# Turning P, Z and the normed rows with transposing DMAs instead of TensorE

## The diff under test

All 464 transposes of 128x128 leave TensorE, with ScalarE's 58 copies and VectorE's 2 copies out of PSUM. SyncE issues DMAs with transpose instead: two per group of P (up to 128x512, straight into PT), two per tile of Z (into QZ), two per normed tile (128x2048, straight into XT). They stand in the same queue as the loads of x_own and the stores to sc_x1. A group's transpose is issued once its split is done and the products three groups back have freed its PT buffer. VectorE splits two groups of the next P before the row maximum where it split three. The last product of Z with the low halves and the last gate and up products of rows 0 to 511 now stand without transposes between them. The diff, cut to its core:

```diff
...
@@ -241,14 +227,17 @@
     s_wqa, s_wqr, s_wqh, s_wql = sem("wq_halved"), sem("wq_reduced"), sem("wq_hi"), sem("wq_lo")
     s_bk7, s_eh, s_el = sem("bank_summed"), sem("bank_hi"), sem("bank_lo")
     s_s, s_mx, s_ex, s_rr = sem("scores"), sem("max_ready"), sem("exp_done"), sem("rowsum_ready")
-    s_ph, s_t, s_ev, s_pv = sem("p_split"), sem("pz_transposed"), sem("pzt_copied"), sem("pv_matmul")
+    s_ph, s_pv = sem("p_split"), sem("pv_matmul")
     s_z, s_zh, s_zl = sem("z_scaled"), sem("z_hi"), sem("z_lo")
     s_pj = [sem(f"proj_in{p}") for p in range(4)]
     s_psh, s_psl = sem("proj_hi"), sem("proj_lo")
     s_xo = [sem(f"xo_in{p}") for p in range(2)]
     s_pm, s_ra, s_var, s_sd, s_rstd = sem("out_matmul"), sem("out_added"), sem("var_ready"), sem("std_ready"), sem("rstd_ready")
     s_nh, s_n1, s_nl = sem("xn_hi"), sem("xn_done"), sem("xn_lo")
-    s_xt, s_xte, s_xtv = sem("xn_transposed"), sem("xt_copied"), sem("xt7_copied")
+    s_pt = [sem(f"p_turned{p}") for p in range(3)]
+    s_zd = sem("z_turned")
+    s_th = [sem(f"xn_hi_turned{p}") for p in range(2)]
+    s_tl = [sem(f"xn_lo_turned{p}") for p in range(2)]
     s_x1o = [sem(f"x1_out{p}") for p in range(2)]
     s_fo = [sem(f"f_out{p}") for p in range(2)]
     s_f0 = sem("f0_in")
@@ -300,16 +289,38 @@
         for i in range(2):
             e.dma_start(out=MSK[i][:], in_=masks[i]).then_inc(s_msk, 16)
 
-        e.wait_ge(s_psl, 4)
-        e.dma_start(out=XO[1][:], in_=x_own[0]).then_inc(s_xo[1], 16)
-        e.wait_ge(s_t, TURN["p", 7, 3] + 1)
+        for n in range(len(GROUPS) + 2):
+            if n < len(GROUPS):
+                q, g = GROUPS[n]
+                w = GW[q][g]
+                e.wait_ge(s_ph, n + 1)
+                if n >= 3:
+                    e.wait_ge(s_pv, n - 2)
+                for k, src in enumerate((PHh[q % 2], PLl[q % 2])):
+                    e.dma_start(out=PT[n % 3][:, k * w:(k + 1) * w].rearrange("p (j c) -> p j c", c=128),
+                                in_=src[:, g * 512:g * 512 + w], transpose=True).then_inc(s_pt[n % 3], 16)
+            if n >= 2 and last_group(n - 2):
+                z_turn(e, GROUPS[n - 2][0])
+            if n == 12:
+
+                e.wait_ge(s_psl, 4)
+                e.dma_start(out=XO[1][:], in_=x_own[0]).then_inc(s_xo[1], 16)
+
+        turned(e, 7, 3)
         e.dma_start(out=XO[0][:], in_=x_own[1]).then_inc(s_xo[0], 16)
         for t in range(NQ):
             if t + 2 < NQ:
                 e.wait_ge(s_ra, 4 * (t + 1))
                 e.dma_start(out=XO[(t + 1) % 2][:], in_=x_own[t + 2]).then_inc(s_xo[(t + 1) % 2], 16)
+
+            e.wait_ge(s_nh, t + 1)
+            e.dma_start(out=XT[t // 4][:, t % 4, 0], in_=XNH[t % 2][:], transpose=True).then_inc(s_th[t % 2], 16)
             e.wait_ge(s_n1, t + 1)
-            e.dma_start(out=sc_x1[t], in_=R[t % 2][:]).then_inc(s_x1o[t % 2], 16)
+            if t < 7:
+                e.dma_start(out=sc_x1[t], in_=R[t % 2][:]).then_inc(s_x1o[t % 2], 16)
+            e.wait_ge(s_nl, t + 1)
+            e.dma_start(out=XT[t // 4][:, t % 4, 1], in_=XNL[t % 2][:], transpose=True).then_inc(s_tl[t % 2], 16)
+        e.dma_start(out=sc_x1[7], in_=R[1][:]).then_inc(s_x1o[1], 16)
         for (i, h), m in SPILL.items():
             e.wait_ge(s_fl, 2 * i + h + 1)
             e.dma_start(out=sc_f[h, i], in_=FO[m % 2][:]).then_inc(s_fo[m % 2], 16)
@@ -347,6 +358,18 @@
                 e.dma_start(out=WDL[dk - 62][:], in_=sc_d[dk - 26]).then_inc(s_wl3, 16)
         y_out(e, 1)
         e.wait_ge(s_yo, 16 * 11)
+
+    def z_turn(e, q):
+        e.wait_ge(s_zl, q + 1)
+        for hl, src in enumerate((ZH, ZL)):
+            o = (q * 2 + hl) * 512
+            e.dma_start(out=QZ[:, o:o + 512].rearrange("p (j c) -> p j c", c=128), in_=src[:], transpose=True
+                        ).then_inc(s_zd, 16)
+
+    def turned(e, q, g):
+
+        n = G0[q] + g
+        e.wait_ge(s_pt[n % 3], 32 * (n // 3 + 1))
 
     def f1_load(e, g):
         e.dma_start(out=F1[g][:].rearrange("p (i c) -> p i c", c=1024),
@@ -482,70 +505,34 @@
             e.activation(P32[q % 2][:, g * 512:g * 512 + w], PSA[:, o:o + w], AF.Exp, bias=NEGM[q % 2][:],
                          scale=1.0, accum_out=RS[q % 2][:, g:g + 1]).then_inc(s_ex, 1)
 
-        def pt_copy(q, g):
-            n, j, w = G0[q] + g, TURN["p", q, g], GW[q][g]
-            e.wait_ge(s_t, j + 1)
-            if n >= 3:
-                e.wait_ge(s_pv, n - 2)
-            e.activation(PT[n % 3][:, 0:2 * w], TB[j % 2][:, 0:2 * w], AF.Copy).then_inc(s_ev, 1)
-
-        def zt_copy(q):
-            j = TURN["z", q, -1]
-            e.wait_ge(s_t, j + 1)
-            e.activation(QZ[:, q * 1024:(q + 1) * 1024], TB[j % 2][:], AF.Copy).then_inc(s_ev, 1)
-
         expo(0, 0)
         expo(1, 0)
-        pt_copy(0, 0)
         expo(2, 0)
         expo(2, 1)
-        pt_copy(1, 0)
         for q in range(NQ):
-            x = SCORE_AT[q]
-            for g in range(NG[q]):
-                n = G0[q] + g
-                if last_group(n) and q:
-                    zt_copy(q - 1)
-                if n + 2 < len(GROUPS):
-                    pt_copy(*GROUPS[n + 2])
-                if g == 0:
-                    for gg in range(sum(PROJ_AT[:q]), sum(PROJ_AT[:q + 1])):
-                        e.wait_ge(s_pj[gg], 64)
-                        e.activation(PSH[:, gg * D:(gg + 1) * D], PRJ[gg][:], AF.Copy).then_inc(s_psh, 1)
-                if x:
-                    for k in range(NG[x]) if last_group(n) else ():
-                        if k >= min(g, NG[x]):
-                            expo(x, k)
-                    if not last_group(n) and g < NG[x]:
-                        expo(x, g)
+            for gg in range(sum(PROJ_AT[:q]), sum(PROJ_AT[:q + 1])):
+                e.wait_ge(s_pj[gg], 64)
+                e.activation(PSH[:, gg * D:(gg + 1) * D], PRJ[gg][:], AF.Copy).then_inc(s_psh, 1)
+            if SCORE_AT[q]:
+                for k in range(NG[SCORE_AT[q]]):
+                    expo(SCORE_AT[q], k)
             e.wait_ge(s_z, q + 1)
+            if q:
+                e.wait_ge(s_zd, 32 * q)
             e.activation(ZH[:], Z32[:], AF.Copy).then_inc(s_zh, 1)
-        zt_copy(7)
-
-        def xt_copy(t, k):
-            e.wait_ge(s_xt, 4 * t + k + 1)
-            dst = XT[t // 4][:, t % 4, k // 2, 8 * (k % 2):8 * (k % 2) + 8, :]
-            e.activation(dst, TB[k][:].rearrange("p (a b) -> p a b", b=128), AF.Copy).then_inc(s_xte, 1)
 
         def norm(t):
             rs, nm = RSTD[:, t % 2:t % 2 + 1], NMR[:, t % 2:t % 2 + 1]
             e.wait_ge(s_rstd, t + 1)
             if t >= 2:
-                e.wait_ge(s_xt, 4 * (t - 1))
+                e.wait_ge(s_th[t % 2], 16 * (t // 2))
             e.activation(XNH[t % 2][:], R[t % 2][:], AF.Identity, bias=nm, scale=rs).then_inc(s_nh, 1)
             e.activation(R[t % 2][:], R[t % 2][:], AF.Identity, bias=nm, scale=rs).then_inc(s_n1, 1)
 
         for t in range(NQ):
-            if t >= 2:
-                for k in range(4):
-                    xt_copy(t - 2, k)
             e.wait_ge(s_var, t + 1)
             e.activation(SD[:, t % 2:t % 2 + 1], VE[:, t % 2:t % 2 + 1], AF.Sqrt).then_inc(s_sd, 1)
             norm(t)
-        for k in range(4):
-            xt_copy(6, k)
-        xt_copy(7, 0)
-        xt_copy(7, 2)
 
         def silu(k):
             i, h = k // 2, k % 2
@@ -697,7 +684,7 @@
                 sl = slice(g * 512, g * 512 + GW[q][g])
                 e.wait_ge(s_ex, G0[q] + g + 1)
                 if q >= 2:
-                    e.wait_ge(s_t, TURN["p", q - 2, min(g, NG[q - 2] - 1)] + 1)
+                    turned(e, q - 2, min(g, NG[q - 2] - 1))
                 ph, pl = PHh[q % 2], PLl[q % 2]
                 e.tensor_copy(ph[:, sl], P32[q % 2][:, sl])
                 e.drain()
@@ -726,11 +713,11 @@
                 proj_lo(gg)
 
             if q + 2 < NQ:
-                p_split(q + 2, 0, 3)
+                p_split(q + 2, 0, 2)
             if SCORE_AT[q]:
                 rowmax(SCORE_AT[q])
-            if q + 2 < NQ and NG[q + 2] > 3:
-                p_split(q + 2, 3, 4)
+            if q + 2 < NQ and NG[q + 2] > 2:
+                p_split(q + 2, 2, 4)
             e.wait_ge(s_pv, G0[q + 1])
             if q:
                 e.wait_ge(s_zh, q)
@@ -758,7 +745,7 @@
         def xn_lo(t):
             e.wait_ge(s_n1, t + 1)
             if t >= 2:
-                e.wait_ge(s_xt, 4 * (t - 1))
+                e.wait_ge(s_tl[t % 2], 16 * (t // 2))
             e.tensor_tensor(XNL[t % 2][:], R[t % 2][:], XNH[t % 2][:], SUB).then_inc(s_nl, 1)
 
         for t in range(NQ):
@@ -781,11 +768,6 @@
             e.drain()
             newton(t % 2, s_rstd)
         xn_lo(7)
-        for k in (1, 3):
-
-            e.wait_ge(s_xt, 28 + k + 1)
-            e.tensor_copy(XT[1][:, 3, k // 2, 8:16, :], TB[k][:].rearrange("p (a b) -> p a b", b=128)).then_inc(s_xtv, 1)
-
         for i in range(IC + 1):
             if i:
```

(80 more changed lines are left out.)

## What the kernel has to compute

```python
Q = x @ WQ.T + bQ                                  # x: (4, 2048, 2048)
K = tile(x @ WK.T + bK, 4); V = tile(x @ WV.T + bV, 4)
scores = where(causal, -inf, Q @ K.T)
Z = (softmax(scores) / sqrt(128)) @ V
x1 = layernorm(x + Z @ proj)
g = silu((x1 @ fp8(gate_w)) * gate_scale)
u = (x1 @ fp8(up_w)) * up_scale
y = layernorm(x1 + ((g * u) @ fp8(down_w)) * down_scale)
```

## Baseline

| | |
|---|---|
| time, median of 3 runs | 2651.96 us (2651.78 to 2652.48) |
| the profiled execution | 2653.11 us, span 2651.6 us |
| cores | 2645.6 to 2651.6 us, granted clock 0.996 to 0.997 of full speed |
| busy in the span | PE 2617.1 us (99%), VectorE 1367.4 (52%), ScalarE 665.2 (25%), GpSimd 226.8 (9%) |
| chain that ended last | PE 98%, VectorE 1%, ScalarE 1% |
| DMA, 16 engines' share of the span | GpSimd's queue 31.2%, SyncE's 17.7% |

### Its profile

One profiled execution on the slowest core, in us unless ns is written; L12 is line 12 of the kernel. 1 busy time (PEld: TensorE's weight loads), 2 busy tenths in 40 slices (PEclk: granted clock), 3 DMA queues, 4 the chain that ended last, 5 costly groups with the idle time before them and its releaser, 6 DMA issues.

```text
span 2651.6 us, 33294 instructions; the slowest of 8 cores (2645.6 to 2651.6 us)
## 1 busy us (share of the span) xinstructions
PE 2617.1 (99%) x12448; PEld 1200.8 (45%) x12448; DVE 1367.4 (52%) x1667; ACT 665.2 (25%) x821; POOL 226.8 (9%) x421
## 2 busy tenths in 40 slices
PE   8999998999999999999999999999999999999998
PEld 3444444455444444444444444444444444444443
DVE  5534422546877777787777777777730111101111
ACT  4223112446323333233332333323310000000001
POOL 0000001000111111111111111111100000000000
PEclk9999999999999999999999999999999999999999
DMA  8743419133555555555555555555645332764201
GB/s 273 214 125 110 112 47 210 48 109 130 152 138 145 149 137 148 138 145 149 136 149 137 145 149 135 148 139 149 157 135 166 104 96 73 215 195 153 80 20 60
DMA packets 107344, 359.31 MB, mean 136 GB/s; under 512 B 12656, under 2 KB 12912, under 8 KB 98992
## 3 DMA queue, kind: packets, MB, share of 16 engines
q0 software_dynamic: 53840, 210.00, 31.2%
q1 hardware_dynamic: 52336, 146.56, 17.7%
q10 hardware_dynamic: 1008, 0.62, 0.1%
HBM read 301.03 MB, written 56.10 MB: 135 GB/s over the span
## 4 chain that ended last, share of the span: by engine, by line
PE 98%; DVE 1%; ACT 1%; DVEq 0%; issue 0%; DMA 0%; ACTq 0%
PE PSA L1033 13%; PE PSB L1034 13%; PE PSA L1034 13%; PE PSB L1033 13%; PE PSA L1092 6%; PE PSA L1091 6%; PE PSB L1091 5%; PE PSB L1092 5%; PE PSA L863 2%; PE PSA L865 2%; PE PSA L864 2%; PE PSB L875 2%; PE PSB L876 2%; PE PSB L877 2%; PE PSB L1061 2%; PE PSB L1060 2%
## 5 line engine op out<-in xcount | busy, mean ns | idle before, releaser
L422 ACT ACTIVATE QM<-QW 128x1024 f32<-128x1024 f32 x288 | 304.4, 1057 | 643.9 <-DVE WG L618 290.3
L616 DVE SCALAR_TENSOR_TENSOR QW<-QM,QW 128x1024 f32<-128x1024 f32 x288 | 352.9, 1225 | 22.2 <-issue 0.4
L1033 PE MATMUL PSA<-XT,WG 128*128 128x512 bf16 x768 | 291.1, 379 | 0.9 <-DVE XT L787 0.9
L1033 PE MATMUL PSA<-XT,WU 128*128 128x512 bf16 x768 | 291.1, 379 | 0.0
L1034 PE MATMUL PSA<-XT,WU 128*128 128x512 bf16 x768 | 291.1, 379 | 0.0
L1033 PE MATMUL PSB<-XT,WG 128*128 128x512 bf16 x768 | 291.1, 379 | 0.0
L1034 PE MATMUL PSB<-XT,WG 128*128 128x512 bf16 x768 | 291.1, 379 | 0.0
L1033 PE MATMUL PSB<-XT,WU 128*128 128x512 bf16 x768 | 291.1, 379 | 0.0
L1034 PE MATMUL PSB<-XT,WU 128*128 128x512 bf16 x768 | 291.1, 379 | 0.0
L1034 PE MATMUL PSA<-XT,WG 128*128 128x512 bf16 x768 | 291.1, 379 | 0.0
L1091 PE MATMUL PSA<-WD,F 128*128 128x512 bf16 x720 | 272.9, 379 | 0.0
(11 more groups left out here) (177 smaller groups left out, 3473.0 us busy)
## 6 DMA issues: line engine op xcount, KB each, us to landing
QW<-wgate POOLq DMA_DIRECT2D x96, 512.0 KB, 5.3
QW<-wup POOLq DMA_DIRECT2D x96, 512.0 KB, 6.5
QW<-wdown POOLq DMA_DIRECT2D x96, 512.0 KB, 5.1
WD<-sc_d SPq DMA_DIRECT2D x86, 512.0 KB, 4.0
sc_d<-DO POOLq DMA_DIRECT2D x96, 256.0 KB, 4.1
PRJ<-proj POOLq DMA_DIRECT2D x16, 1024.0 KB, 19.1
XF<-x_seq_t SPq DMA_DIRECT2D x63, 256.0 KB, 4.8
sc_f<-FO SPq DMA_DIRECT2D x54, 256.0 KB, 2.1
```

The costliest lines, as they stand in the source:

```text
L422: e.activation(QM[j % 2][:], QW[j % 4][:], AF.Copy, bias=0.0, scale=SHIFT).then_inc(s_qv, 1)
L616: e.scalar_tensor_tensor(w[:], m[:], MAGIC_MIN, w[:], MAXOP, SUB)
L1033: e.matmul(b[h], w, XT[h][:, :, 0, d, :], start=d == 0, stop=False)
```

## A guess before measuring

The prediction took TensorE to bound the kernel. It summed -26 (transposes), -5 (old waits), +8 (P's waits), +3 (projections) and +4 (last norm) to -16 us, giving 2636 us, between 2621 and 2695, with chance 0.53 for faster.

## Measured

Slower: a run takes 0.67% more time than it did.

The kernel with the transposing DMAs takes 2669.7 us against 2651.97: slower by 17.7 us, ratio 1.0067 with a 95% interval of 1.0053 to 1.008. The forecast was 2636 us and faster.

What follows compares the result with a forecast made beforehand.

Steps and rivals of the forecast that it cites:

- The 26 us off TensorE: Whole kernel: removing 464 transposes, 14.5 sets of 32 at 1.79 us, takes 26 us off TensorE.
- The 8 us of new waits in the stage of the scores: P's DMA transposes mostly arrive in time, but small row tiles at the start and the crowded queue cost 8 us.
- the 5 us of old waits: Idle time ahead of the transposes of P and Z, 4.5 and 4.8 us, mostly goes: 5 us saved.
- 2.5 us for a pair of P's transposes: Stage of the scores: a pair of 128 KB transposes estimated at about 2.5 us, if transposing is as fast as copying.
- crowded queue: Start of P's transposes: the crowded queue there, with the small row tiles, should cost 8 us.
- 3 us to a transpose of 512 KB: Normed tiles: a 512 KB transpose estimated at 3 us from plain 1,024 KB transfers landing in 4.1 to 5.6 us.
- 6 and 6 us: Projections, per tile: DMA engines already busy 6 of 12.15 us, plus two more transfers of 3 us.
- just filled: Projections: two more transfers of 3 us just fill the shortened 10.4 us a tile on the DMA engines.
- it added 3: Projections: 3 us added to the time for the DMA engines being just filled.
- 1 to 4: Last norm: split and transpose take 14.6 us against 13.8 us of first-half products, so 1 to 4 us of wait.
- The named way to the other side: Transposes at half a copy's rate: 18 us a tile, 47 us over eight tiles, about 2690 us; slower had chance 0.40.
- the other half of that sentence: Slower case, stage of the scores: P's transposes arrive late too; no separate size, within about 2690 us.

## Afterwards

### Why the prediction was wrong

**The main cause.** The first transposes of P ran into GpSimd's loads of proj, the weights of the output projection, which filled all DMA engines. In the kernel after, they were issued at 432.9 to 439.0 us and TensorE stood still for 22.5 us, until 457.8, while GpSimd's queue held 97.5% of the engines with the rows of proj. With three quarters of the proj loads left out the kernel with the DMA transposes took 2646.9 us instead of 2669.6, while the same cut left the kernel before at 2651.9. So the meeting of the two costs about 23 us, more than the 17.7 us by which the change lost.

**How it comes about.** In a shared stretch both queues got equal numbers of packets through, 370 and 372, of 7.1 KB and 0.2 KB. A transpose moved its bytes in some thirty times smaller packets and so got 5.1% of the engines. The Trainium skill, page "DMA: Bandwidth & Descriptors", section "Queues, rings and completion order", says that an engine goes round its queues packet by packet; these counts agree with it. With proj cut in packets of 1.8 KB the counts were equal again (1258 and 1257) and the first wait fell to 8.7 us. The time stayed at 2668.4: the loads of proj still overlapped Z's and later P's transposes, and the waits for P added up to 33.2 us instead of 36.7. So packet size explains who waits while the engines are full; the room came only with less traffic.

**The 26 us off TensorE were right.** 464 transposes left its stream, at 1.79 us for 32.

**The 8 us of new waits in the stage of the scores was the step that failed.** With the 5 us of old waits that it took off, the prediction charged 3 us net for getting P and Z turned; the traces show 36.7 us of waits for P where 9.1 us ahead of the old transposes had been, 27.6 us more. The prediction took 2.5 us for a pair of P's transposes from the landing of plain transfers in a quiet stretch. In a quiet stretch one lands in 2.5 us, and a pair, issued 1.3 us apart, in 3.8. But the six issued up to 460.3 us took 9.6 to 30.7 us each. The DMA share from 425 to 437 us was 1.03 before the change, on GpSimd's account; this stood in the trace of before and was answered with a guess for a "crowded queue". Of the 36.7 us, 24.6 fell beside proj and 12.1 later. The later waits have two kinds of cause. One of 4.7 us, ending at 536.3, and one of 3.9, ending at 564.9, are for transposes that stood in SyncE's queue behind the turning of Z. One of 3.2 us, ending at 547.0, is for a transpose issued at 539.5, just behind a 1 MB load of x_own, that took 7.4 us to land. First this one, then the one ending at 564.9:

```profile
537.57 0.50 SPq L307 DMA_DIRECT2D XO<-x_own  x1
...
539.47 1.46 SPq L300 DMA_TRANSPOSE PT<-PLl  x1
...
547.03 0.38 PE L911 MATMUL PSB<-VH,PT 128*128 128x512 bf16 x1 [3.20 <-DMA PT<-PLl]
```
```profile
558.01 1.17 SPq L366 DMA_TRANSPOSE QZ<-ZH  x1
559.23 1.24 SPq L366 DMA_TRANSPOSE QZ<-ZL  x1
...
560.97 1.24 SPq L300 DMA_TRANSPOSE PT<-PHh  x1
562.26 1.23 SPq L300 DMA_TRANSPOSE PT<-PLl  x1
...
564.92 0.59 PE L911 MATMUL PSB<-VH,PT 128*128 128x512 bf16 x1 [3.95 <-DMA PT<-PLl]
```

Two issues take SyncE 2.6 us, as long as the twelve products of a group take TensorE, so two more for Z put the queue behind. That part was not tried by a run of its own.

**Idle time also cost clock.** The granted clock was 0.70 in the stretch with the long wait (before: 1.00), 0.91 behind it (before: 0.94) and 0.91 around the wait for the normed tiles (before: 1.00). Matmuls that start 0.22 us apart at 2.4 GHz started 0.43 us apart at 1.2 GHz just behind both waits. The prediction had no term for it. Added up over the matmuls of the two traces from 425 us to the second block of feed-forward channels, this cost 12.1 us after the change and 6.0 before. It closes the account of the stage between the first product with V and the first with proj, which took 113.9 us after and 113.6 before although 188 transposes, 10.5 us, had gone: TensorE's waits there grew by 6.4 us (10.0 to 16.4), and the slower matmuls cost 9.4 us instead of 5.9. No run tried the clock by itself.

**The stage of the normed tiles was summed wrongly.** The prediction gave 3 us to a transpose of 512 KB, both as its landing time and as its share of the DMA engines. As a landing time that was too low: alone it landed in 4.3 us, beside x_own and sc_x1 in 6.6 to 7.3. As engine time it was about right: a tile's 1.05 MB of transposes take 5.7 us at 185 GB/s and its 2.1 MB of plain transfers 6.0 us at 349, together an estimated 11.7 us. But the prediction's own 6 and 6 us make 12 us a tile, and it called the 10.4 us of a tile's products "just filled" by them; eight tiles are 13 us short on that reckoning, and it added 3. So the DMA engines became the pace of the stage, the norms came later, and the wait for the last tile was 6.6 us and not 1 to 4. With this part of the change alone the kernel took 2651.9 us: 14.3 us of transposes saved, nothing gained. With the plain transfers taken out of the stage as well, it took 2642.0 to 2642.4 us, and the stage 83.6 us instead of 90.4.

**The named way to the other side**, a slower kernel at about 2690 us, was that transposes run at half a copy's rate, so that a tile takes 18 us. They run at about half (185 against 349 GB/s), but SyncE then needed about 12 us a tile: the sum had given the transposes 12 us of engine time, twice what they take. The sign of the result came from the other half of that sentence, P's transposes arriving late, and from a cause that it didn't name, the queue of another engine. That 2669.7 us lies between the stated bounds owes more to their width than to the mechanism.

### What to carry to other kernels

Moving an engine's transposes to the DMA engines pays only where those have room: look first at the DMA share in the stretch where the first of them is needed, with the loads of all queues in it, and not at landing times from elsewhere. A transfer in small packets beside one in large packets gets a packet for a packet, so each of its packets waits for about one of the other's. Here a packet of proj held an engine 0.55 us (97.5% of 13 us on 16 engines for 370 packets), and a transpose of 128x256 has some 16 packets an engine, which makes an estimated 9 us; the first two transposes of P landed 10.1 us apart. Where transposes of this kind share full engines, count about twice the engine time of plain transfers of their bytes. Add up what the engines must do in a stage and hold the sum against the stage's length. And let no more transfers stand ahead of them in the same queue than the stage can wait for.

### What the runs showed of the hardware

- Transposing DMAs of 128x2048 bf16 from SBUF to SBUF moved 185 GB/s of engine time (6.75 MB in 56.1% of 65 us), plain 1 MB transfers of the same queue, between SBUF and DRAM, 349 (4.34 MB in 49.7% of 25 us).
- A transpose moves in packets of about 250 bytes (6.75 MB in 26728). The issue took SyncE 1.2 us for 128x512 and 1.4 to 2.7 us for 128x2048 with free engines, but about 5 to 6 us beside plain transfers that filled the engines, and 13.6 us once beside proj, for 128x512. For that time SyncE issued nothing else. That it is held because earlier packets still wait is a reading of these times that no run tried.
- Beside transfers in large packets a transpose that otherwise lands in 2.5 us took up to 30.7 us.
